# Product-key attention on 8 cores: gathered table rows weighed on ScalarE instead of VectorE, summed by groups of four, and fetched in part ahead of the pair that uses them

## The chip, the cores and the metric

One Trainium2 chip, 8 NeuronCores, one program on all of them. Each core computes a half of one of four sequences (the stages before the last need all tokens, so most work is repeated on every core). The metric is the device time in microseconds of the slowest core.

## The reference

An audio tower of eight residual blocks over 4 sequences of 742 tokens of 64 features. The change touches one of them, the product-key attention (8 heads, batch b, n tokens):

```
def _L2_ffn_ref(x, Wq_pk, pk_keys, Wq, keys_table, values_table, Wo):
    ...
    q = (x @ Wq).reshape(b, n, HEADS, DIM) * DIM ** (-0.5)
    kv_scores, indices = _pk(x, Wq_pk, pk_keys)
    ind = indices + offsets[None, None, :, None]
    k = jnp.einsum('bnhk,bnhkd->bnhd', kv_scores, keys_table[ind])
    v = jnp.einsum('bnhk,bnhkd->bnhd', kv_scores, values_table[ind])
    sim = jnp.einsum('bihd,bjhd->bhij', q, k)
    ...
    attn = jax.nn.softmax(sim, axis=-1)
    out = jnp.einsum('bhij,bjhd->bhid', attn, v)
    ...
    return out @ Wo
```

For each token and head, _pk scores 64 + 64 side keys, takes the best 16 of each side, adds them to pairs, takes the best 16 of the 4096 pair keys, and returns their softmax and numbers. k and v are then weighted sums of 16 rows of tables with 4096 rows a head. The attention over k and v is causal.

## The kernel before

Tokens lie in 6 tiles of 124 (742 real ones). product_keys handles the 8 heads as four pairs (g = 0 to 3). For a pair, key_pair (line 2590) gets k and v of both heads, then softmax_attention (line 703) attends with them and, beside that, prepares the next pair (following is not None; not in the last attention).

key_pair makes k and v in two ways. Most of it is dense: the table of 4096 rows is multiplied by the exponentials of all scores that lie above a token's cut. That is done for three units of half a head (UNITS), each in 32 steps, so 96 steps n. A step is: TensorE makes 128 x 372 scores (L2636), ScalarE their exponential (L2673), VectorE sets to zero what is below the cut (the pick, L2716), and TensorE multiplies the table by it three steps later (L2663). Four PSUM banks hold scores, so scores n wait for pick n - 4. The fourth half, the first 3 tiles of the second head (GATHERED = 3), is not dense: its 16 rows a token are gathered by number. That is TAKEN = 48 gathers of 124 rows (one row a partition, 128 numbers wide: key and value), tile by tile, 16 picks each.

The gathers are indirect DMAs that GpSimd issues (gather, L2320). They go to a ring of RING = 8 rows, each with a semaphore. VectorE weighs a row as it comes (weigh_row, L2326: total = row x weight + total, in program order behind the pick of its step, 4 rows in 7 steps from step 3 on), and counts it in rows_weighed; GpSimd may issue gather i when row i - 8 is weighed. TensorE transposes the three totals behind the last one (L2648), and ScalarE copies them out.

In pairs 0 to 2 the side scores of the next pair are ranked in the same loop, a tile in each 13 steps: TensorE's side product and ScalarE's copy, then VectorE's rank_sides at steps 2 to 10 of the 13, GpSimd's candidates at step 11 (behind that step's gathers in its queue), and VectorE's rank_pairs from step 11 of the next 13 on, which waits for the candidates. SyncE loads the next weights at the top, and the next table (2 MB) once step 63's products are done.

In the attention, VectorE's order is by steps i of its loop (12 units of work, N + 5 steps): the maximum of step i, then what the dictionaries put there. The numbers of the rows to gather are made so: GpSimd copies the pair places (L751) and makes pair_keys; for each gathered tile t VectorE marks the picked places (mark_picks, L2302, 16 x 52 comparisons a token, at steps MARKS_AT), GpSimd multiplies marks by key numbers (marked_keys, L2308), VectorE sums them (sum_keys, L2313, at steps SUMS_AT), and GpSimd casts them (whole_keys, L2318). All three tiles' numbers are made before GpSimd issues the first 8 gathers, at its queue's end. For pair 0 the numbers are made in first_scores, and its first 8 gathers are issued at the top of key_pair.

```
MARKS_AT, SUMS_AT = {3: 0, 4: 1, 6: 2}, {7: 0, 8: 1, 9: 2}
weighed = lambda n: min(TAKEN, max(0, n - 3) * 4 // 7)
```

## Time and profile before

| | |
|---|---|
| median of three runs | 1715.64 us (1708.95 to 1740.22) |
| the profiled execution | 1709.15 us |
| its span, slowest core | 1707.3 us (cores 1692.8 to 1707.3) |
| mean granted TensorE clock | 0.933 on that core, 0.933 to 0.946 on all |
| TensorE, VectorE, ScalarE, GpSimd busy | 1474.7, 1025.9, 692.7, 383.1 us |
| key pairs and their attentions | about 885 to 1450 us of the span |

A row of a view in time reads: start in us, length in us, engine, line of the kernel, instruction, what it writes and reads with shapes, how often, and in brackets how long the engine was idle before and what ended that. PE is TensorE, DVE VectorE, ACT ScalarE, POOL GpSimd. The program's names are those of buffers: hidden holds exponentials and picks, and, in the attentions, the marks.

### The profile page before, as it was taken

How to read it: one execution, taken by the hardware profiler on the slowest of the kernel's cores; microseconds unless marked ns; L12 is line 12 of the kernel's file. 1: busy time of each engine (PE TensorE's matmuls, PEld its weight loads, DVE VectorE, ACT ScalarE, POOL GpSimd, SP SyncE). 2: the span in 40 equal slices, each digit the busy share in tenths (PEclk: the TensorE clock that was granted, in tenths of full speed). 3: DMA queues.
4: the chain of work that ended last, by engine and by line, in shares of the span. 5: the costliest groups of instructions: out<-in, count | busy, mean ns of one | idle time of the engine just before them, and what ended most of it. 6: DMA issues, size and time to landing. Idle time of an engine off the chain costs nothing. (4 is left out here: it accounts for less than half of the span.)

```text
span 1707.3 us, 30298 instructions; the slowest of 8 cores (1692.8 to 1707.3 us)
## 1 busy us (share of the span) xinstructions
PE 1474.7 (86%) x8111; PEld 1024.4 (60%) x8111; DVE 1025.9 (60%) x3391; ACT 692.7 (41%) x1329; POOL 383.1 (22%) x559
## 2 busy tenths in 40 slices
PE   7888999899997789988769789998998998778887
PEld 4656567675576555566545465565555666565765
DVE  6656743545346555334679777976976775443534
ACT  3245552225531255523425444544544553433232
POOL 2100001000011000000248625834853650000200
PEclk9998998999998999888979999999999999999978
DMA  6300000000002300000011212212131211000000
GB/s 174 91 1 1 1 1 2 1 1 1 1 1 87 106 2 2 1 1 1 1 41 49 81 54 74 85 59 63 37 100 43 51 30 58 12 12 13 1 1 3
DMA packets 28795, 57.36 MB, mean 34 GB/s; under 512 B 14648, under 2 KB 18488, under 8 KB 27096
## 3 DMA queue, kind: packets, MB, share of 16 engines
q1 hardware_dynamic: 13272, 42.94, 8.2%
q0 software_dynamic: 15360, 12.49, 3.1%
q8 instruction: 73, 1.20, 0.3%
q14 instruction: 90, 0.74, 0.1%
HBM read 50.36 MB, written 0.10 MB: 30 GB/s over the span
## 5 line engine op out<-in xcount | busy, mean ns | idle before, releaser
L469 PE MATMUL psum<-nothing_bf,ident_bf 124*124 124x248 bf16 x2324 | 307.8, 293 | 67.4 <-PEq L454 51.6
L2663 PE MATMUL psum<-hidden,tables 128*128 128x372 f32 x768 | 320.8, 503 | 19.4 <-DVE hidden L2716 18.5
L469 PEld LDWEIGHTS psum<-nothing_bf,ident_bf 124*124 124x124 bf16 x2324 | 281.6, 150 | 86.9 <-issue 83.2
L2323 POOL DMA_INDIRECT gathered_rows<-in_rows,picked_keys x192 | 249.4, 1299 | 96.3 <-issue 41.9
L2673 ACT ACTIVATE hidden<-psum 128x372 f32<-128x372 f32 x384 | 183.9, 481 | 195.1 <-PE psum L2636 183.0
L2636 PE MATMUL psum<-score_parts,pair_of_keys 128*128 128x372 f32 x384 | 241.2, 630 | 16.0 <-PEq L454 16.0
L2716 DVE SCALAR_TENSOR_TENSOR hidden<-psum,hidden 128x372 f32<-128x372 f32 x384 | 204.2, 534 | 32.1 <-ACT hidden L2673 29.1
L2663 PEld LDWEIGHTS psum<-hidden,tables 128*128 128x128 f32 x768 | 136.7, 196 | 91.4 <-issue 60.3
L2636 PEld LDWEIGHTS psum<-score_parts,pair_of_keys 128*128 128x128 f32 x384 | 76.1, 199 | 64.0 <-issue 22.2
L1032 POOL TENSOR_TENSOR probs_t_of_part<-probs_t_of_part,weights_shared 124x124 f32<-124x124 f32 x48 | 23.4, 493 | 383.1 <-ACT probs_t_of_part L958 366.1
L463 ACT ACT_TABLE_LOAD x47 | 60.3, 1283 | 95.2 <-PEq L454 95.1
L1868 ACT ACTIVATE expert_hidden<-psum,weights_sequences 128x496 f32<-128x496 f32 x108 | 66.6, 674 | 45.8 <-PE psum L1806 45.4
L1883 DVE TENSOR_TENSOR expert_hidden<-expert_hidden,psum 128x496 f32<-128x496 f32 x96 | 60.9, 667 | 37.6 <-ACT expert_hidden L1868 31.8
L2336 DVE SCALAR_TENSOR_TENSOR weighed_rows<-gathered_rows,row_weights,weighed_rows 124x128 f32<-124x128 f32 x180 | 61.6, 342 | 16.2 <-DMA gathered_rows<-in_rows,picked_keys 16.1
L1374 DVE TENSOR_REDUCE block_maxima<-psum 124x4 f32<-124x496 f32 x96 | 53.8, 605 | 25.6 <-PE psum L1275 16.8
L931 ACT ACTIVATE probs<-psum,neg_max_of_part 124x744 f32<-124x744 f32 (+4 forms) x66 | 43.1, 654 | 60.0 <-DVE neg_max_of_part L853 53.5
L852 DVE TENSOR_REDUCE neg_max_of_part<-psum 124x1 f32<-124x744 f32 (+4 forms) x66 | 42.8, 648 | 40.4 <-PE psum L775 34.1
L1806 PE MATMUL psum<-token_parts,mixture_weight_parts 128*128 128x496 f32 x216 | 63.2, 399 | 2.0 <-PEq L454 2.0
L1806 PEld LDWEIGHTS psum<-token_parts,mixture_weight_parts 128*128 128x128 f32 x216 | 38.6, 188 | 27.1 <-issue 21.2
L2186 POOL MEMSET qt_of_part<- 64x752 f32 x1 | 0.7, 719 | 237.9 <-SPq L454 237.9
L1272 PE MATMUL psum<-head_keys,head_queries 128*124 128x496 f32 (+3 forms) x128 | 42.7, 399 | 10.8 <-DVE head_queries L1398 5.4
L1824 PE MATMUL psum<-expert_hidden,weights_sequences 128*64 128x496 f32 x216 | 51.1, 592 | 0.2 <-DVE expert_hidden L1883 0.2
(579 smaller groups left out, 2550.1 us busy)
## 6 DMA issues: line engine op xcount, KB each, us to landing
tables<-in_tables SPq DMA_DIRECT2D x8, 2048.0 KB, 9.4
windows<-in_x SPq DMA_DIRECT2D x12, 504.0 KB
score_parts<-score_parts SPq DMA_DIRECT2D x48, 93.0 KB, 2.2
gathered_rows<-in_rows,picked_keys POOLq DMA_INDIRECT x192, 3.6
layer_weights<-in_layers SPq DMA_DIRECT2D x5, 480.0 KB, 4.7
tables<-in_pack_late SPq DMA_DIRECT2D x1, 1872.0 KB, 7.5
weights_own<-in_pack_own SPq DMA_DIRECT2D x1, 1718.0 KB, 8.2
expert_hidden<-in_mixture SPq DMA_DIRECT2D x1, 1152.0 KB, 12.8
```

What stands on the lines that cost most here:

```text
L463: act.preload_act_table(func)
L469: pe.matmul(self.bank(bank)[0:P, 0:2 * P], self.identb[:, :], self.still[:, :], start=True, stop=True)
L1374: dve.tensor_reduce(BM(n)[:, a, 4 * h:4 * h + size[h]], B[0:P, 0:size[h] * P].rearrange("p (b c) -> p b c", c=P), AX.X, ALU.max).then_inc( ...
L1806: last = pe.matmul(U(n), wt, src[:, cols(h)], start=(k == 0), stop=(k == 1))
L1868: act.activation(G(n), U(n), ACT.Gelu, bias=hidden_bias(e, c)).then_inc(s["hidden_act"], 1)
L1883: dve.tensor_tensor(G(n), G(n), B(n // 2), ALU.mult).then_inc(s["hidden_used"], 1)
L2323: pool.indirect_dma_start(row, None, self.dram["rows"], bass.IndirectOffsetOnAxis(ap=self.KEYS[:, i:i + 1], axis=0))\
L2336: ins = dve.scalar_tensor_tensor(total, row, weight, total, ALU.mult, ALU.add)
L2636: pe.matmul(Z(n), self.PICK[:, 128 * (c % 8):128 * (c % 8) + 128], self.SPLIT[:, u, c // 8, 0:width(u)], start=True, stop=True).then_inc(s ...
L2663: pe.matmul(KV(u), self.TABLES[u // 2][:, 128 * c:128 * c + 128], PK(m), start=(c == 0), stop=(c == NC - 1)).then_inc(s["pv_ready"], 1)
L2673: act.activation(E(n), Z(n), ACT.Exp).then_inc(s["exp_ready"], 1)
L2716: dve.scalar_tensor_tensor(PK(n), Z(n), 0.0, E(n), ALU.is_gt, ALU.mult).then_inc(s["picked"], 1)
```

## The change

The ring holds RING = 4 groups of GROUP = 4 rows. ScalarE weighs each row in place (a copy scaled by its weight), after waiting once a group for all four. VectorE adds whole groups (sum_rows, 4 x 128 numbers; the second group of a tile adds itself to the first one, so it needs both slots) and at a tile's end folds four sums to two (fold_rows). TensorE no longer transposes a total but adds its two halves by products with the identity. GpSimd's gathers go out by groups at the steps of gather_at; a slot is free when its group is summed, and for a tile's first group when the second is. In pair 0 weighing starts at step 17 with a group in 6 steps, else at step 3 with a group in 7. In the attentions mark 0 stands ahead of step 0 and key sum 0 in step 3, key sums 1 and 2 in steps 7 and 8. GpSimd casts tile 0's numbers first and issues its first three groups (12 gathers) between the products of marks 0, 1 and 2. Pair 0 issues them at its top.

The semaphore rows_summed is added to the list. The rest of the diff:

```diff
@@ -76,9 +76,10 @@
 UNITS = [(0, 0), (0, 1), (1, 1)]
-GATHERED, PICKS, RING = 3, 16, 8
-MARKS_AT, SUMS_AT = {3: 0, 4: 1, 6: 2}, {7: 0, 8: 1, 9: 2}
+GATHERED, PICKS, GROUP, RING, EARLY = 3, 16, 4, 4, 3
+MARKS_AT, SUMS_AT = {0: 0, 4: 1, 6: 2}, {3: 0, 7: 1, 8: 2}
 TAKEN = GATHERED * PICKS
+GROUPS = TAKEN // GROUP
@@ -750,12 +751,15 @@
                     self.pair_keys(pool, link, following)
-                    for t in range(GATHERED):
-                        self.marked_keys(pool, t)
-                    for t in range(GATHERED):
+                    self.marked_keys(pool, 0)
+                    self.whole_keys(pool, link, 0)
+                    self.gather(pool, 0)
+                    self.marked_keys(pool, 1)
+                    self.gather(pool, 1)
+                    self.marked_keys(pool, 2)
+                    self.gather(pool, 2)
+                    for t in range(1, GATHERED):
                         self.whole_keys(pool, link, t)
-                    for i in range(RING):
-                        self.gather(pool, i)
@@ -873,6 +877,8 @@
+                if following is not None:
+                    self.mark_picks(dve, MARKS_AT[0])
                 for i in range(N + 5):
@@ -883,7 +889,7 @@
                         self.cut_totals(dve, link)
-                    if following is not None and i in MARKS_AT:
+                    if following is not None and i and i in MARKS_AT:
                         self.mark_picks(dve, MARKS_AT[i])
@@ -2317,24 +2323,40 @@
-    def gather(self, pool, i):
-        row = self.GATHER[:, i % RING, :]
-        pool.indirect_dma_start(row, None, self.dram["rows"], bass.IndirectOffsetOnAxis(ap=self.KEYS[:, i:i + 1], axis=0))\
-            .then_inc(self.table_rows_here[i % RING], 16)
-    def weigh_row(self, dve, g, i):
-        s = self.s
+    def gather(self, pool, q):
+        for r in range(GROUP):
+            at = self.KEYS[:, GROUP * q + r:GROUP * q + r + 1]
+            pool.indirect_dma_start(self.GATHER[:, q % RING, r, :], None, self.dram["rows"], bass.IndirectOffsetOnAxis(ap=at, axis=0))\
+                .then_inc(self.table_rows_here[q % RING], 16)
+    def weigh_row(self, act, g, i):
+        q, r = divmod(i, GROUP)
         t, k = divmod(i, PICKS)
-        row, total, weight = self.GATHER[:, i % RING, :], self.WEIGHED[:, t, :], self.WEIGHT[:, t, k:k + 1]
-        dve.wait_ge(self.table_rows_here[i % RING], 16 * (TAKEN // RING * g + i // RING + 1))
-        if k == 0:
-            ins = dve.tensor_scalar(total, row, weight, None, ALU.mult)
+        row = self.GATHER[:, q % RING, r, :]
+        if r == 0:
+            act.wait_ge(self.table_rows_here[q % RING], 16 * GROUP * (GROUPS // RING * g + q // RING + 1))
+        act.activation(row, row, ACT.Copy, scale=self.WEIGHT[:, t, k:k + 1]).then_inc(self.s["rows_weighed"], 1)
+    def sum_rows(self, dve, q):
+        s, per = self.s, PICKS // GROUP
+        if q % per == 0:
+            return
+        dve.wait_ge(s["rows_weighed"], GROUP * (q + 1))
+        if q % per == 1:
+            one = self.GATHER[:, (q - 1) % RING]
         else:
-            dve.wait_ge(s["rows_weighed"], i)
-            ins = dve.scalar_tensor_tensor(total, row, weight, total, ALU.mult, ALU.add)
-        ins.then_inc(s["rows_weighed"], 1)
+            dve.wait_ge(s["rows_summed"], q - 1)
+            one = self.ROW_SUMS
+        dve.tensor_tensor(self.ROW_SUMS, one, self.GATHER[:, q % RING], ALU.add).then_inc(s["rows_summed"], 1)
+    def fold_rows(self, dve, q):
+        s, half = self.s, GROUP // 2
+        dve.wait_ge(s["rows_summed"], q)
+        dve.tensor_tensor(self.WEIGHED[:, q * GROUP // PICKS], self.ROW_SUMS[:, 0:half], self.ROW_SUMS[:, half:], ALU.add).then_inc(s["rows_summed"], 1)
@@ -2607,8 +2629,11 @@
         more = g + 1 < PKH // 2
-        weighed = lambda n: min(TAKEN, max(0, n - 3) * 4 // 7)
-        TAKEN_BY = next(n for n in range(N) if weighed(n) == TAKEN)
+        FROM, EVERY = (17, 6) if g == 0 else (3, 7)
+        weighed = lambda n: min(TAKEN, max(0, n - FROM) * GROUP // EVERY)
+        sum_at = {FROM + EVERY * (q + 1) + 1: q for q in range(GROUPS)}
+        gather_at = {(0 if q == 0 else FROM + EVERY * q + 4 if q % RING != 1 else FROM + EVERY * (q + 1) + 3): q + 3 for q in range(GROUPS - 3)}
+        SUMMED = FROM + EVERY * GROUPS + 2
         sides = self.CW8[(g + 1) % 2]
@@ -2641,11 +2666,13 @@
                         self.keep(pe, 0.5, 5)
-                    if n == TAKEN_BY + 2:
-                        pe.wait_ge(s["rows_weighed"], TAKEN)
+                    if n == SUMMED + 2:
+                        pe.wait_ge(s["rows_summed"], GROUPS)
                         pe.wait_ge(s["out_done"], 2)
                         for t in range(GATHERED):
-                            last = pe.transpose(self.bank(5)[:, P * t:P * t + P], self.WEIGHED[:, t, :], self.w("ident")[0:P, 0:P])
+                            for half in range(GROUP // 2):
+                                last = pe.matmul(self.bank(5)[:, P * t:P * t + P], self.WEIGHED[:, t, half, :], self.w("ident")[0:P, 0:P],
+                                                 start=(half == 0), stop=(half == GROUP // 2 - 1))
                         last.then_inc(s["turned"], 1)
@@ -2676,7 +2703,9 @@
                         act.activation(self.RZ[:, 0:width(u)], SHARE(u), ACT.Copy).then_inc(s["reciprocals_ready"], 1)
-                    if n == TAKEN_BY + 3:
+                    for i in range(weighed(n), weighed(n + 1)):
+                        self.weigh_row(act, g, i)
+                    if n == min(SUMMED + 3, N - 1):
                         act.wait_ge(s["turned"], 1)
@@ -2686,13 +2715,14 @@
             def _(pool):
-                if g == 0:
-                    for i in range(RING):
-                        self.gather(pool, i)
+                for q in range(EARLY if g == 0 else 0):
+                    self.gather(pool, q)
                 for n in range(N):
-                    for i in range(weighed(n) + RING, min(TAKEN, weighed(n + 1) + RING)):
-                        pool.wait_ge(s["rows_weighed"], i - RING + 1)
-                        self.gather(pool, i)
+                    if n in gather_at:
+                        q = gather_at[n]
+                        if q >= RING:
+                            pool.wait_ge(s["rows_summed"], q - RING + ((q - RING) % RING == 0))
+                        self.gather(pool, q)
                     t, at = divmod(n, STEP)
@@ -2714,8 +2744,10 @@
                     dve.scalar_tensor_tensor(PK(n), Z(n), 0.0, E(n), ALU.is_gt, ALU.mult).then_inc(s["picked"], 1)
-                    for i in range(weighed(n), weighed(n + 1)):
-                        self.weigh_row(dve, g, i)
+                    if n in sum_at:
+                        self.sum_rows(dve, sum_at[n])
+                    if n - 1 in sum_at and sum_at[n - 1] % RING == RING - 1:
+                        self.fold_rows(dve, sum_at[n - 1])
                     if u and c == lag + ahead:
@@ -3155,8 +3187,9 @@
         t.WEIGHT = t.sb("row_weights", [P, GATHERED, PICKS])
-        t.GATHER = t.sb("gathered_rows", [P, RING, 2 * D])
-        t.WEIGHED = t.sb("weighed_rows", [P, GATHERED, 2 * D])
+        t.GATHER = t.sb("gathered_rows", [P, RING, GROUP, 2 * D])
+        t.WEIGHED = t.sb("weighed_rows", [P, GATHERED, GROUP // 2, 2 * D])
+        t.ROW_SUMS = t.sb("row_sums", [P, GROUP, 2 * D])
         t.product_keys()
```

## Rows read from the trace of the kernel before

**Rows 1.** The page's first part: busy us, share of the span, instructions.

```profile
PE 1474.7 (86%) x8111; PEld 1024.4 (60%) x8111; DVE 1025.9 (60%) x3391; ACT 692.7 (41%) x1329; POOL 383.1 (22%) x559
```

**Rows 2.** Windows of pairs 1 and 3: length; busy us of PE, PEld, DVE, ACT, POOL; clock.

```profile
1060.00:1080.00 20.00, 19.10 (x66) 11.04 (x65) 20.00 (x103) 10.05 (x22) 16.71 (x22) 1.00 0.16 40
1340.00:1360.00 20.00, 20.00 (x77) 13.50 (x75) 17.16 (x40) 11.76 (x25) 16.19 (x13) 1.00 0.18 42
```

**Rows 3.** The picks, by pair: ns min/median/max, first and last start.

```profile
L2716 DVE SCALAR_TENSOR_TENSOR hidden<-psum,hidden x96: 520/530/548, 886.6 to 986.3; 128x372 f32<-128x372 f32 x96
...
L2716 DVE SCALAR_TENSOR_TENSOR hidden<-psum,hidden x96: 517/530/548, 1036.3 to 1130.3; 128x372 f32<-128x372 f32 x96
...
L2716 DVE SCALAR_TENSOR_TENSOR hidden<-psum,hidden x96: 514/526/547, 1180.5 to 1273.3; 128x372 f32<-128x372 f32 x96
...
L2716 DVE SCALAR_TENSOR_TENSOR hidden<-psum,hidden x96: 531/546/550, 1323.5 to 1403.2; 128x372 f32<-128x372 f32 x96
```

**Rows 4.** TensorE's groups by form, 885 to 1405 us: busy us, mean ns.

```profile
L2204 PE MATMUL psum<-cut_weights,side_queries 128*124 128x256 f32 x36 | 11.8, 413 | 0.9 <-DVE sq L703 0.9
...
L2648 PE MATMUL psum<-weights_first,weighed_rows 124*128 124x124 f32 x12 | 2.0, 271 | 0.4 <-DVE weighed_rows L2336 0.4
```

**Rows 5.** GpSimd in time, pair 0: start us, us, instruction, idle before.

```profile
906.12 1.29 POOL L2323 DMA_INDIRECT gathered_rows<-in_rows,picked_keys  x1 [0.30 <-DVE weighed_rows L2336]
...
909.26 1.30 POOL L2323 DMA_INDIRECT gathered_rows<-in_rows,picked_keys  x1 [0.19 <-issue]
```

**Rows 6.** VectorE's groups by form, whole span: busy us, mean ns, idle before.

```profile
L2336 DVE SCALAR_TENSOR_TENSOR weighed_rows<-gathered_rows,row_weights,weighed_rows 124x128 f32<-124x128 f32 x180 | 61.6, 342 | 16.2 <-DMA gathered_rows<-in_rows,picked_keys 16.1
...
L527 DVE TENSOR_TENSOR xn_of_part<-xn_of_part,stat_of_part 124x384 f32<-124x384 f32 x16 | 8.2, 555 | 1.7 <-DVE stat_of_part L524 1.7
```

**Rows 7.** ScalarE's groups by form, whole span.

```profile
L2673 ACT ACTIVATE hidden<-psum 128x372 f32<-128x372 f32 x384 | 183.9, 481 | 195.1 <-PE psum L2636 183.0 <-DVE hidden L2716 11.1
...
L923 ACT ACTIVATE probs_t_of_part<-psum 124x248 f32<-124x248 f32 x12 | 4.5, 377 | 6.5 <-PE psum L786 6.5
...
L565 ACT ACTIVATE stat_of_part<-stat_of_part 124x6 f32<-124x6 f32 x14 | 2.9, 208 | 25.8 <-DVE stat_of_part L517 22.7 <-DVE stat_of_part L541 3.0
```

**Rows 8.** VectorE in time, pair 1: pick 18, and the stall behind pick 71.

```profile
1054.86 0.53 DVE L2716 SCALAR_TENSOR_TENSOR hidden<-psum,hidden 128x372 f32<-128x372 f32 x1
...
1109.88 0.35 DVE L2336 SCALAR_TENSOR_TENSOR weighed_rows<-gathered_rows,row_weights,weighed_rows 124x128 f32<-124x128 f32 x1 [3.46 <-DMA gathered_rows<-in_rows,picked_keys]
```

**Rows 9.** VectorE in time, pair 3: picks 18 and 81.

```profile
1340.02 0.55 DVE L2716 SCALAR_TENSOR_TENSOR hidden<-psum,hidden 128x372 f32<-128x372 f32 x1 [0.25 <-ACT hidden L2673]
...
1391.17 0.55 DVE L2716 SCALAR_TENSOR_TENSOR hidden<-psum,hidden 128x372 f32<-128x372 f32 x1 [0.20 <-ACT hidden L2673]
```

**Rows 10.** The gathers' line, pair 1: durations, and issue to landing.

```profile
L2323 POOL DMA_INDIRECT gathered_rows<-in_rows,picked_keys x48: 1286/1290/1444, 1019.2 to 1115.3; - x48
...
DMA to landing us min/median/max: 3.4/3.7/10.2
```

**Rows 11.** VectorE in time, the first of the three attentions.

```profile
990.70 0.93 DVE L852 TENSOR_REDUCE neg_max_of_part<-psum 124x1 f32<-124x744 f32 x1 [1.97 <-PE psum L775]
...
999.55 1.02 DVE L2302 TENSOR_TENSOR hidden<-weights_own,pair_place_numbers 124x832 f32<-124x832 f32 x1
...
1002.27 1.28 DVE L2302 TENSOR_TENSOR hidden<-weights_own,pair_place_numbers 124x832 f32<-124x832 f32 x1
...
1012.94 0.80 DVE L852 TENSOR_REDUCE neg_max_of_part<-psum 124x1 f32<-124x620 f32 x1 [0.83 <-PE psum L775]
...
1013.96 1.02 DVE L2313 TENSOR_REDUCE picked_key_numbers<-hidden 124x16 f32<-124x832 f32 x1
...
1018.67 0.68 DVE L852 TENSOR_REDUCE neg_max_of_part<-psum 124x1 f32<-124x496 f32 x1 [0.47 <-PE psum L775]
```

**Rows 12.** GpSimd in time, the same attention.

```profile
1000.72 1.95 POOL L2308 TENSOR_TENSOR hidden<-hidden,pair_keys 124x832 f32<-124x832 f32 x1 [8.75 <-DVE hidden L2302]
...
1019.25 1.33 POOL L2323 DMA_INDIRECT gathered_rows<-in_rows,picked_keys  x1 [0.92 <-POOL picked_keys L2318]
```

More of the change, by code:

```diff
@@ L310 @@
         "jobs_ready", "jobs_done", "windows_summed", "jobs_done_a", "jobs_done_d", "cuts_ready", "maxima_placed", "rows_cleared_0", "rows_cleared_1", "attention_taken",
-        "rows_weighed"]
+        "rows_weighed", "rows_summed"]
 class Semaphores:
```

## The prediction

> **What bounds the kernel now.** I read the busy shares first [rows 1]: TensorE 86%, VectorE and ScalarE well below. They say little here, since only one stretch, 885 to 1404 us, is touched: four key pairs, with a causal attention behind each. So next the windows of that stretch [rows 2]. In pair 1 VectorE is busy 20.00 of 20 us and TensorE 19.1; in pair 3, which ranks nothing for a pair to come, TensorE is at 20.00 and VectorE at 17.2. Then the picks (L2716), one in each of a pair's 96 steps [rows 3]: first to last start 99.7 us in pair 0, 94.0 in pair 1, 92.8 in pair 2, 79.7 in pair 3. Pair 3 is TensorE's own pace: from step 18 to step 81, 51.15 us, 0.81 a step, of which startup is no part [rows 9]. The six side score products of each other pair are 12 records of 0.41 us [rows 4], partly overlapped: about 0.5 us a product, 3 us a pair. So pairs 0 to 2 have at most 17 + 11 + 10 = 38 us to give back.
>
> Last I read GpSimd's queue in order of time, for it issues the gathers. One gather after another starts every 1.595 us (1.29 of work, 0.30 of issue); with a tile's candidate block between them two gathers start 909.26 - 906.12 = 3.14 us apart, so a block adds 1.55 us [rows 5]. A tile is 13 steps, 7.4 gathers: 11.8 + 1.55 = 13.4 us, or 1.03 us a step. VectorE's pace in pair 1: (1109.88 - 3.46 - 1054.86) / 54 steps, from pick 18 to the stall behind pick 71, is 0.95 [rows 8]. GpSimd is thus as full as VectorE, and only the rows fetched ahead hide it. That is what I build on.
>
> **The change, part by part.** All T(n) are us from a pair's first pick.
>
> VectorE: a pair loses 48 weighings of 0.342 (three of the 48 have no sum to add to), 16.4 us [rows 6]. It gets nine sums of 512 elements and three of 256. Sums with both inputs in SBUF: 384 elements take 0.555 [rows 6], 832 elements of the marks 1.02 [rows 11], so 1.04 ns an element: 0.69 and 0.42, 7.5 us a pair. Net 8.9 us less, 0.09 a step: 0.95 becomes 0.86, just above TensorE's 0.81 to 0.84. This gain counts only where nothing else is late.
>
> ScalarE: 48 weighings of 128 elements. A copy of 248 elements takes 0.377, one of 6 elements 0.208 [rows 7]; 0.70 ns an element between them gives 0.29 for 128 (bounds 0.21 and 0.38): 14 us a pair. The exponential, 0.48 a step [rows 7], and four weighings make 7 x 0.48 + 4 x 0.29 = 4.5 of seven steps' 5.7 us: hidden. But the first weighing of a group waits for four rows, with the next exponentials behind it, and picks and products behind those. A late group now stops the pair through ScalarE, as a late row did through VectorE.
>
> TensorE: six full products for three transposes: 12 records near 0.27 for 3 [rows 4], partly overlapped, +0.5 us a pair (0.3 to 2.4).
>
> **GpSimd in the pairs.** Its order of issue is the core; SyncE's queue, with the table and weight loads, keeps its order. In pairs 1 to 3 groups 0 to 2 are already there, group 3 goes out at step 0. Group 4 waits for the first sum, at step 18, since it needs group 0's slot and the sum reads two slots. Then all 32 gathers of groups 4 to 11 follow back to back, and in pairs 1 and 2 candidates 1 to 4 stand among them, candidate 4 behind group 11. Rank work at steps 37, 50, 63, 76 waits for them.
>
> Pair 1. Pick 18 is at 18.5 now [rows 3, 8], 16.5 in pair 3 [rows 3, 9]; I take 17.5 and a step of 0.83 behind it. The sum is done at 18.8. Groups 4, 5 and candidate 1: +12.76 + 1.55 = 33.1, wanted at T(37) = 17.5 + 19 x 0.83 = 33.3. Groups 6, 7, candidate 2: 47.4, wanted at 44.1: VectorE waits 3.3. Groups 8, 9, candidate 3: 61.7, wanted at 58.9: 2.8. Groups 10, 11, candidate 4: 76.0, wanted at 73: 3. Then 19 steps at 0.83 and 0.9 for the ranking in between: 92.7, against 94.0. One more thing falls into it: the 2 MB table load starts once step 63's products are done. Now it stops VectorE 3.46 us [rows 8], as a landing grows from 3.7 to 10.2 us [rows 10]. After, group 10 goes out beside the load and is wanted at step 74; its rows land near 76, so up to 1.5 us comes on top. Pair 1: 92.7 to 94.5, I take 94.0, no change. Pair 2 by the same sum: 92.8 to about 94, +1.
>
> Pair 0 fetches all in the pair. 16 gathers and candidate 0 take 25.7 + 1.55 = 27.3, wanted at step 24 (T = 23): a wait of 4. Step 30's sum is done at 33.8. 32 gathers + three candidate blocks (2, 3, 4) are 51.04 + 4.65: 89.5, the last row lands 2 us after its issue ends: 91.5. It is wanted at step 84, so 12 steps follow, 9.5 us: 101.0, now 99.7. Group 9 beside the load may cost 1 more: +1.7.
>
> Pair 3 has no candidates. Sum at 17.7, 32 gathers: 68.7, landed 70.7. Group 11 is weighed at step 81, now at 67.6 [rows 3, 9]. The twelve us that follow stay, with 0.5 for TensorE: +3.5 (+3.0 at least, as 51.04 us of gathers can't start before step 18). The cause is plain: gathers take 6.38 us a group, seven steps 5.7.
>
> Now the ring frees single rows: gathering begins at step 4 (T 6.6), but 8 rows rather than 12 lie ready. Four gathers less (6.4 us) and 12 us more of waiting for the slot about cancel.
>
> **The attention (three of them).** Mark 0 moves up, in front of the first maximum. VectorE stands idle there 1.97 us [rows 11]; the mark takes 1.02 and must wait for GpSimd's first cast, so it ends some 0.2 us late. Key sum 0 takes mark 0's place at 999.6, its cast ends at 1000.9. The first gather comes 0.92 behind it [rows 12], 1001.8. Four gathers: 1008.2, less 0.3. The product of mark 1 (1.95, [rows 12]) ends at 1009.9, key sum 1 wants it at 1010.9: hidden. Four gathers more, 1016.4; the product of mark 2 ends at 1018.3. But key sum 2 now stands in step 8, where VectorE arrives at 1013.96 [rows 11]. It waits 4.3 us, and behind it stand that step's output copy, turned probabilities, and the next maximum, on which ScalarE and TensorE hang. In return step 9 loses a key sum (1.02) and one idle stretch of 0.47 goes [rows 11]. Left: 4.3 - 1.5 + 0.2 = 3.0, I take 2.9 an attention, 8.7 in all. Bounds: -1.0 (one key sum off VectorE's queue, the wait wholly hidden in the later gaps of 0.8 to 1.5 us) and +4.5.
>
> Sum: 1.7 + 0 + 1 + 3.5 + 8.7 = +14.9 us. The profiled execution took 1709.15 us (span 1707.3); so 1724. The median of the three runs shown (1708.95 to 1740.22) is 1715.64, 6.5 above it; the two lower runs and the profiled one have a mean of 1711.2, 2 above it, and I add those 2: 1726.
>
> A rule that bears on it: a gather beside VectorE's row weighing takes 1.29 us in the median and 1.44 at most [rows 10]. The Trainium skill, SBUF — State Buffer, section "Who interferes with whom", says a VectorE instruction with two SBUF inputs holds off a GpSimd one that reads SBUF. By that rule the new 512-wide sums could hold a gather for their whole length; it is the slow rival below.
>
> **Rivals.**
> (a) Evens out, 1709 to 1716, say 1713: the key sum's wait disappears in later gaps and only pairs 0 and 3 lose. For it: TensorE's tail of the attention waits on copies anyway. Against: VectorE stands idle only 0.83 us in the twelve us before step 8 [rows 11], so a delay travels on.
> (b) Faster: GpSimd isn't binding, since gathers go faster or the waits fall where there is slack, and pairs 0 to 2 come down towards TensorE's pace: from 1711 with +3.5 for pair 3 and -38 at most it is 1677, with half of the 38 it is 1696; 1677 to 1704. For it: VectorE is full now [rows 2]. Against: the 1.595 us are the same in every row, with VectorE busy or idle.
> (c) Slower: the two-input sums hold up gathers. Where gathers set the end, nine sums of 0.69 cost up to 6.2 us a pair, 25 us in all: 1751. It decides once a gather beside a sum lasts 1.9 instead of 1.29. For it: the mark (two inputs) takes 1.02 alone but 1.28 beside GpSimd's product [rows 11]. Against: gathers beside row weighings, also two inputs, lengthen by 0.15 at most.
>
> **How the numbers follow.** Forecast 0.62 (its own range 1716 to 1736), (a) 0.18, (b) 0.12, (c) 0.08. The range takes (a) whole and the forecast with all attention waits at 4.5, gathers a little longer, and the spread between 1709 and 1716 of the times before: 1706 to 1744; what is left out is (b) and (c), 0.2. A change of 2% is 34 us, about what this measurement tells from none. Faster by over 2% (under 1681) is the far end of (b): 0.04. Slower by over 2% (over 1750) is half of (c) and an unlucky median: 0.07. Within: 0.89.
>
> **What would show it.** In the profile after: key sum 2 (line of the marks' reduction) with an idle time of 4 us on GpSimd's product, three times, and attentions 2 to 4 us longer. VectorE waiting for GpSimd's candidates 3 us each at steps 50, 63 and 76 of pairs 1 and 2; gathers from step 18 on with no gap but 0.30. Pair 3's ScalarE waiting for gathered rows some 0.7 us at each of the last groups, its picks spanning 83 us. VectorE's busy time 36 us lower, ScalarE's 54 higher, and neither seen in the total. I am wrong if candidate blocks are never waited for, if the key sum's wait is under 1 us, or if the pairs' spans fall below 90 us.

## The result, and the profile after

| | before | after |
|---|---|---|
| median of 12 runs each | 1712.19 us (1707.72 to 1740.22) | 1721.68 us (1718.92 to 1774.45) |
| ratio | | 1.0076, 95% interval 1.0045 to 1.0107 |
| span of the profiled execution, slowest core | 1707.3 us | 1741.2 us (other cores 1714.3 to 1732.8) |

The change costs about 13 us, 0.8%. In some executions the cores of one die ran some per cent longer: the ratios leave these out (the medians above, which don't, are only 9.5 us apart), and where the profile itself is of such an execution (e1, e3, e4 and e7, with cores 0 to 3 longer) the medians of cores 4 to 7 alone lie within 1.7 us of those in the table below.

The page's first part after is of core 1. VectorE is busy 11 us less than in [rows 1] (36 forecast), ScalarE 50 more (54 forecast); on core 4, of which the rows before were, it is 12.4 less (1013.5) and 48.7 more (741.4):

```profile
PE 1479.6 (85%) x8147; PEld 1027.9 (59%) x8147; DVE 1014.8 (58%) x3247; ACT 742.4 (43%) x1521; POOL 386.8 (22%) x559
```

Core 4 is read in what follows (its span is 1732.8 us). Its first pick stands at 907.6 us, 21 later than before: the stretch ahead, which the change doesn't touch, ran at a granted clock of 0.89 in this execution and of 0.92 in the one before. So spans aren't compared, only stretches inside the pairs. The same two stretches as in [rows 2], ten or more steps into pair 1 and into pair 3. In pair 1 VectorE is busy all 20 us as before, and TensorE 19.7 (19.1 before):

```profile
1078.00:1098.00 20.00, 19.70 (x72) 12.22 (x70) 20.00 (x101) 14.71 (x37) 15.28 (x20) 1.00 0.13 31
1366.00:1386.00 20.00, 20.00 (x76) 13.49 (x75) 14.98 (x29) 15.63 (x39) 16.35 (x13) 1.00 0.16 38
```

And the picks by pair, which answer to [rows 3]:

```profile
L2746 DVE SCALAR_TENSOR_TENSOR hidden<-psum,hidden x96: 517/536/547, 907.6 to 1010.4; 128x372 f32<-128x372 f32 x96
...
L2746 DVE SCALAR_TENSOR_TENSOR hidden<-psum,hidden x96: 518/534/547, 1062.5 to 1154.1; 128x372 f32<-128x372 f32 x96
...
L2746 DVE SCALAR_TENSOR_TENSOR hidden<-psum,hidden x96: 520/534/548, 1206.1 to 1297.2; 128x372 f32<-128x372 f32 x96
...
L2746 DVE SCALAR_TENSOR_TENSOR hidden<-psum,hidden x96: 534/545/547, 1350.0 to 1432.7; 128x372 f32<-128x372 f32 x96
```

One core is not enough where cores differ by ten microseconds, so from here on a pair's length (first pick to last) and an attention's (last pick to the next pair's first) are medians of the eight cores' picks, worked out from such rows. All kernels of this study in one table, us:

| kernel | pair 0 | pair 1 | pair 2 | pair 3 | attentions | time against before |
|---|---|---|---|---|---|---|
| before | 98.9 | 94.2 | 93.1 | 79.4 | 49.7, 49.9, 50.2 | 1 |
| after | 105.6 | 90.8 | 91.1 | 82.7 | 52.3, 52.0, 52.8 | 1.0076 |
| e1_multiply_first | 104.6 | 90.8 | 91.2 | 82.7 | 47.3, 48.7, 48.2 | 1.0001 (0.9983 to 1.0019) |
| e2_table_late | 104.2 | 92.3 | 91.6 | 82.4 | 51.3, 52.0, 52.8 | 1.0086 (1.0065 to 1.0108) |
| e3_attention_of_before | 104.1 | 94.0 | 94.2 | 85.1 | 50.1, 49.7, 50.2 | 1.0094 (1.0064 to 1.0124) |
| e4_weigh_on_dve | 107.8 | 93.3 | 94.7 | 82.5 | 52.4, 52.3, 52.0 | 1.0175 (1.0119 to 1.0231) |
| e5_ring_of_five | 100.2 | 88.5 | 86.2 | 78.1 | 53.8, 52.4, 52.7 | 1.0009 (0.998 to 1.0037) |
| e6_all_three | 96.5 | 84.3 | 84.3 | 78.1 | 49.4, 47.1, 48.6 | 0.9882 (0.9836 to 0.9927) |
| e7_before_table_late | 93.8 | 90.1 | 89.8 | 80.1 | 49.9, 50.2, 50.1 | 0.9933 (0.9904 to 0.9963) |
| e8_half_groups | 102.6 | 90.9 | 91.1 | 80.6 | 47.4, 47.1, 48.9 | 0.997 (0.9946 to 0.9994) |
| e9_pair0_early | 96.5 | 91.1 | 91.2 | 82.6 | 49.4, 47.1, 48.6 | 0.9976 (0.994 to 1.0012) |
| e10_pair0_slack | 102.0 | 84.5 | 84.2 | 78.1 | 47.3, 47.1, 47.5 | 0.9882 (0.9847 to 0.9918) |
| e11_candidates_first | 97.6 | 84.3 | 84.5 | 78.1 | 47.4, 47.1, 48.9 | 0.9892 (0.9874 to 0.991) |

So the change cost 6.7 us in pair 0 and 3.3 in pair 3, gave back 3.5 and 2.0 in pairs 1 and 2, and cost 7.3 in the three attentions: +11.8, beside 13 measured (8 to 18 by the interval).

The groups by form of core 4, whole span, have the prices that were estimated: a weighing on ScalarE (0.29 expected), the sums (0.69 and 0.42):

```profile
L2340 ACT ACTIVATE gathered_rows<-gathered_rows,row_weights 124x128 f32<-124x128 f32 x192 | 76.3, 397 | 41.9 <-DMA gathered_rows<-in_rows,picked_keys 41.9
...
L2353 DVE TENSOR_TENSOR row_sums<-row_sums,gathered_rows 124x512 f32<-124x512 f32 x24 | 16.5, 686 | 0.0
...
L2359 DVE TENSOR_TENSOR weighed_rows<-row_sums 124x256 f32<-124x256 f32 x12 | 5.1, 424 | 0.0
```

The last number group of the first row is the thing to see: ScalarE waited 41.9 us for rows in the four pairs. The waits of core 4 (total us, times, longest) for pair 0, then VectorE's for candidates in pairs 0, 1 and 2, then ScalarE's in pair 3:

```profile
ACT gathered_rows L2340 <- DMA gathered_rows<-in_rows,picked_keys: 15.4, 7, 3.5
...
DVE best_pairs L2255 <- POOL pair_candidates L2283: 3.7, 2, 3.4
...
DVE best_pairs L2255 <- POOL pair_candidates L2283: 3.1, 3, 1.5
...
DVE best_pairs L2255 <- POOL pair_candidates L2283: 2.9, 3, 1.4
...
ACT gathered_rows L2340 <- DMA gathered_rows<-in_rows,picked_keys: 9.8, 7, 1.9
```

GpSimd in time on core 4: the wait of group 4 for its slot in pairs 0, 1 and 3, 33.4, 17.3 and 15.7 us after each pair's first pick; the forecast had 33.8, 18.8 and 17.7:

```profile
941.03 1.30 POOL L2330 DMA_INDIRECT gathered_rows<-in_rows,picked_keys  x1 [4.97 <-DVE row_sums L2353]
...
1079.76 1.31 POOL L2330 DMA_INDIRECT gathered_rows<-in_rows,picked_keys  x1 [6.38 <-DVE row_sums L2353]
...
1365.66 1.29 POOL L2330 DMA_INDIRECT gathered_rows<-in_rows,picked_keys  x1 [9.64 <-DVE row_sums L2353]
```

The gathers' line in pair 1, 36 gathers as three groups came earlier; the slowest landing fell from 10.2 to 5.1 us on this core [rows 10]:

```profile
L2330 POOL DMA_INDIRECT gathered_rows<-in_rows,picked_keys x36: 1286/1290/1705, 1062.3 to 1134.2; - x36
...
DMA to landing us min/median/max: 3.4/3.7/5.1
```

In the first attention VectorE (core 4, in time; these answer to [rows 11]) shows something that nobody forecast. Key sum 2 (1043.18) has no idle time ahead of it. But an addition of 12 numbers a row takes 2.95 us:

```profile
1013.87 1.03 DVE L2308 TENSOR_TENSOR hidden<-weights_own,pair_place_numbers 124x832 f32<-124x832 f32 x1 [1.04 <-POOL pair_place_numbers L752]
...
1030.80 0.17 DVE L2385 TENSOR_TENSOR stat_of_part<-stat_of_part 124x12 f32<-124x12 f32 x1
1031.08 2.95 DVE L2386 TENSOR_TENSOR pair_cut<-pair_cut,stat_of_part 124x12 f32<-124x12 f32 x1
...
1042.16 0.80 DVE L856 TENSOR_REDUCE neg_max_of_part<-psum 124x1 f32<-124x620 f32 x1 [2.16 <-PE psum L779]
1043.18 1.02 DVE L2319 TENSOR_REDUCE picked_key_numbers<-hidden 124x16 f32<-124x832 f32 x1
```

GpSimd at the same moment, answering to [rows 12]: the last gather of group 0, and behind it the product of mark 1, which reads two SBUF tiles and ends 0.03 us before VectorE's addition does (1034.00 and 1034.03):

```profile
1030.73 1.29 POOL L2330 DMA_INDIRECT gathered_rows<-in_rows,picked_keys  x1 [0.31 <-issue]
1032.05 1.95 POOL L2314 TENSOR_TENSOR hidden<-hidden,pair_keys 124x832 f32<-124x832 f32 x1
```

That line has four instances a run: one ahead of pair 0, three in the attentions. Its row of before and of after (ns min/median/max), core 4:

```profile
L2364 DVE TENSOR_TENSOR pair_cut<-pair_cut,stat_of_part x4: 172/173/173, 868.4 to 1294.0; 124x12 f32<-124x12 f32 x4
```

```profile
L2386 DVE TENSOR_TENSOR pair_cut<-pair_cut,stat_of_part x4: 173/2956/2958, 887.7 to 1318.2; 124x12 f32<-124x12 f32 x4
```

The median tells that all three in the attentions are long. It is the same on all eight cores.

Gathers are lengthened too, the other way round. A sum of VectorE runs as this gather of pair 1 starts, and the gather takes 1.71 us in place of 1.29:

```profile
1091.00 0.68 DVE L2353 TENSOR_TENSOR row_sums<-row_sums,gathered_rows 124x512 f32<-124x512 f32 x1
1091.14 1.71 POOL L2330 DMA_INDIRECT gathered_rows<-in_rows,picked_keys  x1 [0.30 <-issue]
```

Over the eight cores, every one of the 61 gathers that start with a sum under way (begun at least 0.05 us earlier, with at least 0.15 to go) is longer, 1.40 to 1.74 us, and none of the 127 that were under way when a sum started is (1.30 at most). Where both start within 0.05 us, gathers take up to 1.85. All together that is 3.2 us a core in the four pairs.

Three pairs of theories to test: in the attentions the product of mark 1 holds VectorE's addition (P), against the gathers doing it (G); in pair 0 the table load is what makes rows late (T), against GpSimd's stream of gathers with its wait for the ring; in pairs 1 and 2 either VectorE's relief or the early third group gave the gain.

### The profile page after: what moved, and what is told of

It reads as the page before. It is cut to its first block and busy times, and to the rows that moved or that the text cites. A ratio compares the mean times of both kernels' runs of the same rounds, so it can differ in the third digit from the quotient of the medians.

```text
span 1741.2 us, 30038 instructions; the slowest of 8 cores (1714.3 to 1741.2 us)
## 1 busy us (share of the span) xinstructions
PE 1479.6 (85%) x8147; PEld 1027.9 (59%) x8147; DVE 1014.8 (58%) x3247; ACT 742.4 (43%) x1521; POOL 386.8 (22%) x559
## 5 line engine op out<-in xcount | busy, mean ns | idle before, releaser
L2330 POOL DMA_INDIRECT gathered_rows<-in_rows,picked_keys x192 | 252.7, 1316 | 132.5 <-issue 90.1
L2700 ACT ACTIVATE hidden<-psum 128x372 f32<-128x372 f32 x384 | 182.2, 481 | 148.6 <-PE psum L2661 104.1
L464 ACT ACT_TABLE_LOAD x47 | 60.3, 1283 | 94.7 <-PEq L455 94.6
L2340 ACT ACTIVATE gathered_rows<-gathered_rows,row_weights 124x128 f32<-124x128 f32 x192 | 76.0, 396 | 12.0 <-DMA gathered_rows<-in_rows,picked_keys 11.5
L929 ACT ACTIVATE probs_t_of_part<-psum 124x496 f32<-124x496 f32 (+1 forms) x66 | 32.6, 495 | 47.3 <-PE psum L790 40.9
## 6 DMA issues: line engine op xcount, KB each, us to landing
expert_hidden<-in_mixture SPq DMA_DIRECT2D x1, 1152.0 KB, 15.7
```

The lines of the kernel that those rows point to most:

```text
L464: act.preload_act_table(func)
L2330: pool.indirect_dma_start(self.GATHER[:, q % RING, r, :], None, self.dram["rows"], bass.IndirectOffsetOnAxis(ap=at, axis=0))\
L2340: act.activation(row, row, ACT.Copy, scale=self.WEIGHT[:, t, k:k + 1]).then_inc(self.s["rows_weighed"], 1)
L2700: act.activation(E(n), Z(n), ACT.Exp).then_inc(s["exp_ready"], 1)
```

## The experiments

**e1_multiply_first.** In the attention, in GpSimd's queue:

```
 self.marked_keys(pool, 0)
 self.whole_keys(pool, link, 0)
-self.gather(pool, 0)
 self.marked_keys(pool, 1)
+self.gather(pool, 0)
 self.gather(pool, 1)
-SUMS_AT = {3: 0, 7: 1, 8: 2}
+SUMS_AT = {3: 0, 7: 1, 11: 2}
```

> The changed kernel, but GpSimd multiplies the keys of the second marked tile (marked_keys 1) ahead of the first group's gathers, not behind them. Theory P: the 2.9 us that one VectorE instruction on pair_cut lasts in each attention (0.17 before) is VectorE's shared access to SBUF, held while that GpSimd multiply of two SBUF inputs runs; moved ahead, it no longer falls beside VectorE's cut, the instruction is back at about 0.2 us, each attention is 2 to 2.5 us shorter (about 50 from the last pick of a pair to the first of the next, where the changed kernel has 52.2), and the time falls by some 6 to 7 us, to about 1.003 or 1.004 of the kernel before. Rival G: it is the gathers that hold the port; they still fall beside the cut, so the instruction stays near 2.9 us, the attentions stay at 52 and the ratio near 1.008.

Ratio 1.0001. The addition is back at its old length (core 4, same view; it is 0.17 on all eight cores):

```profile
L2386 DVE TENSOR_TENSOR pair_cut<-pair_cut,stat_of_part x4: 171/171/172, 868.0 to 1293.0; 124x12 f32<-124x12 f32 x4
```

and it is so beside a gather. GpSimd in time, the first two gathers of the attention; VectorE's addition starts at 1012.15, in the last 0.13 us of the first one, and the subtraction ahead of it, also of two SBUF inputs and 0.17 long, lies wholly inside that gather:

```profile
1010.95 1.33 POOL L2330 DMA_INDIRECT gathered_rows<-in_rows,picked_keys  x1 [0.19 <-issue]
1012.59 1.29 POOL L2330 DMA_INDIRECT gathered_rows<-in_rows,picked_keys  x1 [0.30 <-issue]
...
```

```profile
1011.87 0.17 DVE L2385 TENSOR_TENSOR stat_of_part<-stat_of_part 124x12 f32<-124x12 f32 x1
1012.15 0.17 DVE L2386 TENSOR_TENSOR pair_cut<-pair_cut,stat_of_part 124x12 f32<-124x12 f32 x1
```

P holds, G falls. The size was underrated: the attentions fell by 3.4 to 4.9 us each, below those of before as well. The expectation named only the product's place, but the edit has a second part, key sum 2 in step 11 and not in step 8. It wasn't tried alone, so how much of the fall beyond the 2.78 us of the addition is its doing stays open.

**e2_table_late.** `sp.wait_ge(s["pv_ready"], 2 * NC)` becomes `N - 6`, ahead of load_table.

> The changed kernel, but SyncE starts the load of the next pair's table when 90 of the 96 chunks of the pair are done rather than 64. Theory T: most of what pair 0 lost (105.6 us from first to last pick against 98.9 before) is gathered rows landing behind that load (ScalarE waits 11.5 us for one group of them, at the step where the load starts); so pair 0 falls by 7 to 9 us to about 97, pairs 1 and 2 by 0 to 2 and the ratio to about 1.002. Rival Q: the gathers of pair 0 are late of themselves, by the ring of four groups; then pair 0 stays within 2 us of 105.6 and the ratio near 1.008.

Ratio 1.0086: nothing gained. Pair 0 fell by 1.4 us, pair 1 grew by 1.5. T falls as the main cause. ScalarE's waits for rows in pair 0 are as long in sum as in the changed kernel. On core 2, one of the five with a single long wait beside the load, they are only spread over more groups (first the changed kernel, then e2):

```profile
ACT gathered_rows L2340 <- DMA gathered_rows<-in_rows,picked_keys: 16.6, 4, 10.1
```

```profile
ACT gathered_rows L2340 <- DMA gathered_rows<-in_rows,picked_keys: 16.5, 7, 4.1
```

**e7_before_table_late.** The same edit in the kernel before.

> The kernel before the change with nothing altered but the start of the next pair's table load: at 90 of 96 chunks rather than 64. Theory O: the load's collision with the gathered rows is an old cost, which VectorE paid in the kernel before as well; pairs 0 to 2 (98.9, 94.2, 93.1 us) fall by 1 to 4 us each and the ratio is 0.994 to 0.998. Rival: with rows asked for one at a time from a ring of eight the kernel before rides over the load; the pairs stay within 0.5 us and the ratio is 1.000. In either case nothing of the change's own loss is in it.

Ratio 0.9933; pairs 0 to 2 fell by 5.1, 4.1 and 3.3 us. There the load was what made rows late. VectorE's waits for rows in pair 0, core 4, before and with the edit:

```profile
DVE weighed_rows L2336 <- DMA gathered_rows<-in_rows,picked_keys: 9.2, 4, 6.8
```

```profile
DVE weighed_rows L2336 <- DMA gathered_rows<-in_rows,picked_keys: 3.7, 5, 1.0
```

With the load out of the way, the change costs more than it seemed to: pair 0 is 104.2 against 93.8, 10.4 us and not 6.7. The load hid a part of the loss in the comparison, and it made the gain of pairs 1 and 2: with the load late in both kernels they are 92.3 and 91.6 against 90.1 and 89.8, longer by 2.2 and 1.8 us.

**e9_pair0_early.** On top of e1: `FROM, EVERY = (17, 6) if g == 0` becomes `(8, 7)`.

> e1_multiply_first, but in pair 0 the weighing starts at step 8 with a group every 7 steps, not at step 17 with one every 6. Theory R: pair 0 is GpSimd's stream of 48 gathers (75 us) with a hole of 5 us in it, in which the fifth group waits for the ring slot that the sum at step 30 frees; with that sum at step 23 the hole goes, and each group is asked for only every 6.9 us against the 6.24 that it takes: pair 0 falls from 104.6 to 98 or 99 us, nothing else moves, ratio about 0.997. Rival L: pair 0 is late by the table load of 2 MB alone; then ScalarE's long wait beside it stays and pair 0 stays over 103.

Pair 0 fell by 8.1 us to 96.5, the largest single step: R holds against L. The edit moves the first sum and slows the asking at once, so the two aren't told apart. GpSimd no longer waits for a sum in pair 0, and ScalarE still has one long wait of 8.0 us on core 4, where the pair is 98.0 long (102.8 in the changed kernel). In return the first attention grew from 47.3 to 49.4 (the last sum is now at step 93, not 90, and the transposes and copies of the totals fall behind the last pick), which the expectation lacked. The ratio, 0.9976, is 2.5 thousandths below e1's, with 1 inside its interval.

**e8_half_groups.** On top of e1: ring slots 1 to 3 get two semaphores, and ScalarE waits for two rows at a time.

```
-if r == 0:
-    act.wait_ge(self.table_rows_here[q % RING], 16 * GROUP * (GROUPS // RING * g + q // RING + 1))
+rows = 2 if q % RING else GROUP
+if r % rows == 0:
+    act.wait_ge(self.table_rows_here[self.half_at(q, r)], 16 * rows * (GROUPS // RING * g + q // RING + 1))
```

> e1_multiply_first, but ScalarE waits for two rows of a group and then for the other two, not for all four at once (in ring slots 1 to 3; slot 0 stays whole). Theory W: what pairs 0 and 3 lost is that GpSimd's stream of gathers ends late and a whole group of four has to be there before its first row is weighed; halves give back 3.1 us (two gathers of 1.56) wherever the last groups are waited for: pair 0 falls from 104.6 to about 101.5, pair 3 from 82.7 to about 80, pairs 1 and 2 by 0 to 1, the ratio from 1.000 to about 0.997. Rival: the end of the stream alone counts and the weighing of the second half waits just as long; then pairs 0 and 3 stay within 1 us and the ratio near 1.000.

Pair 0 fell by 2.0 and pair 3 by 2.1, pairs 1 and 2 not at all; ratio 0.997. W holds at two thirds of its size: waiting for whole groups is a cost where gathers set the pace, and only there.

**e3_attention_of_before.** The attention's marks, key sums and gathers as before ({3, 4, 6}, {7, 8, 9}, two groups at the end of GpSimd's queue), the third group at the pair's top.

> The changed kernel with the attention of the kernel before: no mark of keys at its top, GpSimd multiplies and casts first and gathers two groups at the end, the third group at the top of the pair. The whole loss of the attentions is in that part of the change: they go back to 49.9 us (from 52.2), 7 us in all. The pairs themselves: if the early third group is what shortened pairs 1 and 2 (90.8 and 91.1 us against 94.3 and 93.1 before), they go back by 1 to 3 us each and the ratio is about 1.007; if the shortening is the weighing that left VectorE, they stay within 0.5 us and the ratio is about 1.004.

The attentions are back at 50; but pairs 1 to 3 grew by 3.2, 3.1 and 2.4 us, so that the ratio is 1.0094, no better than the change. The early third group is worth 8.7 us in the pairs, and its attention costs 7.1: about even.

**e4_weigh_on_dve.** weigh_row becomes `dve.tensor_scalar(row, row, weight, None, ALU.mult)` in VectorE's queue, ahead of the sums.

> The changed kernel, but the rows are weighed singly on VectorE in the place where they are needed, and no longer on ScalarE. If VectorE's work beside the picks sets pairs 1 and 2, the 48 weighings of a pair, at a guess of 0.15 to 0.2 us each, lengthen each pair by up to 7 to 9 us and the ratio is about 1.02. If VectorE has slack, or waits in any case for the rows, the pairs stay within 2 us and the ratio near 1.008.

A weighing takes VectorE 0.276 us in the median and 0.364 in the mean (192 of them, 69.8 us on core 4), above the guess: the 48 beside an idle GpSimd take 0.27 to 0.29, but of the 106 that start inside a gather some take up to 0.81. Pairs 0 to 2 grew by 2.2, 2.5 and 3.6 us, pair 3 not at all (cores 4 to 7 alone: 3.7, 2.6, 2.7 and -0.5). The ratio, 1.0175, rests on three executions, 1731.15, 1732.80 and 1756.55 us; the medians of the stretches explain 7.7 us of the 17 against the changed kernel, and the two shorter executions alone would show about 8. The relief of VectorE is thus real in the pairs that rank, but of the 17.5 us a pair that it takes from VectorE only 2.2 to 3.7 come through.

**e5_ring_of_five.** RING is 5, the slot is (12g + q) mod 5, the sum of rows is kept in the ring's own slots, pair 0 issues two groups at its top and not three (the attentions still issue three) and starts weighing at step 20 and not 17, and the steps at which gathers are issued are written by hand: `(12, 13, 25, 34, 40, 51, 52, 64, 77, 78)` for groups 2 to 11 of pair 0, `(0, 1, 19, 26, 33, 38, 47, 54, 64)` for groups 3 to 11 of the others.

> The changed kernel with five slots in the ring rather than four (the sum of rows is then kept in the ring's own slots), the gathers of a pair issued as early as those slots allow and GpSimd's candidates put ahead of the late groups. If the ring is what holds GpSimd's gathers back (5.0 us of waiting in pair 0, 6.4 in pair 1), pair 0 falls from 105.6 to 97 to 100, pair 3 from 82.7 to about 80, pairs 1 and 2 lose the 3 us of waits for candidates and come to 88 to 90, and the attentions stay at 52; ratio about 1.000. If it is GpSimd's own pace of 1.56 us a gather, all pairs stay within 1 us and the ratio near 1.008.

Pair 0 fell by 5.4, pairs 1 to 3 by 2.3, 4.9 and 4.6 us; the attentions stayed but for the first (+1.5, its last sum at step 93); ratio 1.0009. So the ring, with the order in the queue, held the gathers back, not GpSimd's pace alone. Pair 3 has no candidates and is the clean case: GpSimd's first wait for a slot falls from 9.6 to 3.2 us on core 4, and ScalarE waits for no row any more.

**e6_all_three.** e5 with the edits of e1 and e2.

> e5_ring_of_five with the multiply of e1_multiply_first and the table load of e2_table_late. The savings should add: attentions 47.4 us, pair 0 about 96 to 99, pairs 1 and 2 88 to 90, pair 3 about 80; some 12 to 17 us below the kernel before, ratio 0.990 to 0.993. If the pairs are at TensorE's pace already, only e1's part remains and the ratio is about 1.000.

0.9882, with e10 the lowest ratio of the study: 1692.33 us median. The savings more than add up: pairs 1 and 2 are 84.3 long, 4.2 and 1.9 us below e5, where 88 to 90 was expected. The likely cause is the load, which meets the rows again once they are asked for on time, though moving it was worth nothing in e2; e1's part, also in this edit, left those pairs as they were when it was tried alone. ScalarE's wait for rows in pair 1, core 4, in e5 and in e6:

```profile
ACT gathered_rows L2344 <- DMA gathered_rows<-in_rows,picked_keys: 4.0, 1, 4.0
```

```profile
ACT gathered_rows L2344 <- DMA gathered_rows<-in_rows,picked_keys: 0.9, 1, 0.9
```

A window of pair 1 of e6, core 3, shows what bounds it now: TensorE busy 82.45 of 84 us at a granted clock of 1.00 (its full level, 2.4 GHz).

```profile
1030.00:1114.00 84.00, 82.45 (x312) 54.09 (x311) 79.20 (x362) 61.56 (x152) 57.17 (x90) 1.00 0.20 50
```

**e10_pair0_slack.** e6 with `(5, 7)` for pair 0 and its gathers at `(5, 12, 14, 22, 28, 38, 45, 52, 56, 63)`.

> e6_all_three with the plan of pair 0 taken from e9_pair0_early: weighing from step 5 with a group every 7 steps (ending three steps earlier than there), the gathers ordered to match. If the 11.7 us for which ScalarE still waits for rows in pair 0 are the short time asked of each group, pair 0 falls from 96.5 to 91 to 93 us, and the first attention from 49.4 to 47.4, since the last sum is at step 90 and not 93: ratio 0.984 to 0.986 instead of 0.988. If pair 0 is at TensorE's own pace, for which its clock of 0.93 speaks, it stays over 95 and only the attention's 2 us are gained: 0.987.

The attention gave its 2 us; pair 0 went the other way, from 96.5 to 102.0, a rise that neither expectation has. VectorE's waits for candidates in pair 0, core 5:

```profile
DVE best_pairs L2255 <- POOL pair_candidates L2283: 6.6, 2, 4.6
```

My plan had put the candidate block of step 63 behind all the gathers.

**e11_candidates_first.** In e10, `56, 63` becomes `64, 65`.

> e10_pair0_slack with one thing altered: in pair 0 the last two groups of gathers are issued behind the candidate block of step 63, not ahead of it. Theory S: pair 0 took 102.0 us there because that block ran only when all 48 gathers had gone out (82 us into the pair), and VectorE waited 4.6 us for it at step 76 with 19 steps still to go; with the block ahead, VectorE finds it ready, pair 0 falls from 102.0 to 93 to 96 us, the attentions stay at 47.3 and the ratio is 0.984 to 0.987. Rival A: asking for the rows earlier than GpSimd can send them is what costs (ScalarE waited ten times, 13.8 us in all, behind which its exponentials queued); then pair 0 stays over 99 and the ratio at 0.988 or above.

Pair 0 is 97.6: 4.4 us back, between what S gave (93 to 96) and what A gave (over 99), while the ratio is in A's range. Core 5 shows no wait for candidates any more, core 0 one of 2.2 us (7.0 in e10), and on core 0 ScalarE still waits for rows eleven times, 17.0 us in all (14.2 in e10). So the block's place was the larger part of the 5.5 us; that asking for rows early costs the rest is likely and not shown. Against e6 pair 0 is 1.1 us longer and the first attention 2.0 shorter: the ratio, 0.9892, can't be told from 0.9882.

## Why the prediction was right, and where it wasn't

Forecast 1726 us, measured 1721.68; +14.9 us by its sum, +13 measured. The direction was right, and so was the stream of gathers, issued back to back behind a late first sum. That the total came so close is in good part luck. Of the five terms of the sum only pair 3 was right in size and in cause; pair 0 was forecast 5.0 us too low, pairs 1 and 2 together 6.5 too high, and the attentions came out for another reason. One of the prediction's own signs of being wrong also came: key sum 2 waits under 1 us in most attentions.

- **Pair 0, forecast +1.7, measured +6.7.** The stream was right: on core 4 the last gather's issue ends 89.6 us after the first pick (89.5 forecast), the last group is weighed at 92.0 (91.5), the pair is 102.8 long (101.4 by the sum). Two terms were too small. The steps behind the last group were to take 9.5 us and take 10.8 here, and 11.7 on core 4 of e2. And on five cores ScalarE waits 10.1 to 11.7 us for one group beside the table load, so that the median over the cores is 105.6; of "may cost 1 more" only 0.4 stands in the sum, and e2 gives 1.4. With the load late in both kernels pair 0 is still 10.4 us longer after the change (e7), so most of the loss is the plan's: starting at step 17 makes the ring wait and asks for every group in 6 steps, and e9, which alters both, takes 8.1 off.
- **Pair 1, forecast 0 (92.7 to 94.5 us), measured -3.5; pair 2, forecast +1, measured -2.0.** Two steps failed. One is "I take 17.5" for pick 18: on core 4 pick 17 stands at 14.2 us, pick 18 at 15.2. The sum (17.3 against 18.8), the stream and the last candidate block (74.6 against 76.0) all come 1.4 to 1.5 us earlier, and the sum's own 92.7 becomes 91.3, where core 4 has 91.6. The other is the load. The prediction put it at 3.46 us before and up to 1.5 after. By e7 the kernel before lost 4.1 and 3.3 us in these pairs with it; by e2 the changed kernel lost nothing, for without it the pairs are 1.5 and 0.5 longer. The waits for candidates were there, 3.1 us in sum on core 4 and up to 6.1 on others, not 9. (Two of the wanted times are also reckoned 0.5 to 0.7 us late: 47.4 + 13 x 0.83 is 58.2, not 58.9, and 61.7 + 10.8 is 72.5, not 73.) Against the kernel before, e3 finds 3.2 and 3.1 us in the early group and e4 2.5 and 3.6 in VectorE's relief; these overlap and don't add up.
- **Pair 3, forecast +3.5, measured +3.3.** Right in its parts: gathers from 15.7 us on (17.7), the last one issued by 67.5 (68.7), seven waits of ScalarE, 1.9 at most. e5 takes the ring wait away, and pair 3 is 78.1, below before.
- **Attentions, forecast +2.9 each by key sum 2's wait of 4.3 us, measured +2.6, +2.1, +2.5.** Right in size by luck, wrong in cause. Key sum 2 was to wait 4.3 us each time. It waits in 12 of the 24 attentions of the eight cores, 2.3 us once and 0.2 to 1.2 else (on core 4 only in the third, 0.74). The time went into one VectorE addition held for 2.78 us, and e1 shows that its length comes from the product's place in GpSimd's queue. VectorE, held there and then idle 2.16 us for TensorE, comes to key sum 2 at 1043.18 us, when the product of mark 2 has ended (1042.26). What I missed was to look at what stands beside each moved GpSimd operation, though the prediction names the very row that tells of it: a mark of 1.02 us takes 1.28 beside the product [rows 11].
- **Costs and busy times.** VectorE's busy time fell by 12.4 us on core 4, not 36. In the groups by form the weighings take 65.9 us away and the sums add 29.8, as reckoned. Of the difference 8.3 are the held additions and 5 are other instructions grown a little. The last 10 are no work at all: the records of neighbouring instructions overlap, by 167 us in all before and 157 after, and busy time counts an overlap once. ScalarE's weighing took 0.397 us against 0.29 (above the upper bound of 0.38), the sums 0.686 and 0.424 against 0.69 and 0.42. ScalarE's busy time met its 54 by luck: the weighings are 76.3 us, of which 27 overlap with other records. The 20 us of ScalarE that the first price makes more have no effect, for ScalarE is idle a third of a pair (61.6 busy of 84 in the window of e6).
- **Rival (c)** was right in kind and wrong in size: sums do hold up gathers, but only those that start during a sum, 1.85 us at most and never 1.9, 3.2 us a core in all and not 25. In the Trainium skill, SBUF — State Buffer, section "Who interferes with whom", a VectorE instruction with two SBUF inputs contends with a GpSimd instruction that reads SBUF, and "Issue order, not op shape, decides who blocks." The prediction used it on gathers only. The gathers beside sums agree with it (61 of 61 longer with the sum first, 0 of 127 with the gather first), and so does the direction of the hold where GpSimd's instruction is a product of two tiles (2.95 us against 0.17). A gather under way held no two-input addition (0.17). One thing remains unexplained: the held addition is recorded as starting 0.97 us before the product.

## What to carry to other kernels

When work is moved in the queue of one of two engines that share access to SBUF, list what the other engine does at that moment: a 0.17 us instruction on the critical chain became 2.95 us, and swapping two neighbours in the queue, with one reduction moved three steps later, gave back all that the change cost. A ring of buffers that is freed only by a sum over several of its slots stalls its own supply: find the first release, count the transfers behind it, and place the short jobs of the same queue (the candidates) ahead of them. Repeat an experiment that gave nothing once the bound has moved: the late table load was worth 0 in the changed kernel, 0.7% in the one before, and with the larger ring likely some 6 us in pairs 1 and 2 together. And compare with the old kernel's own losses taken out: the gain of pairs 1 and 2 was a loss that the old kernel had from the load.

## What was unexpected of the hardware

- VectorE's two-input addition beside GpSimd's product: 2.95 us for 124 x 12 elements, on all eight cores and in all three attentions; beside a gather: 0.17.
- A gather that starts while a two-input sum of VectorE is well under way: 1.40 to 1.74 us in place of 1.29; one that was there first: 1.30 at most.
- A weighing of 128 elements in place by a factor a row took ScalarE 0.397 us and VectorE 0.276 (up to 0.82 beside gathers), ScalarE's copy of 248 elements out of PSUM 0.377 [rows 7]: on ScalarE the small tile was no cheaper.
- The start of 2 MB of table load made single groups of gathered rows 10 to 12 us late (ScalarE's longest wait, on five of eight cores). In e2, with the load moved, no wait is over 4.4 us, but their sum is the same, for the stream of gathers still ends last.
